# Value side behind the first scores in three attention layers, and a first asking group of one tile in two of them

**Profiler page.** How to read it: one execution, slowest core, us unless ns; L and a number is a source line. 1 busy time by engine, 2 the same in 40 slices (tenths; PEclk the granted TensorE clock), 3 DMA queues, 4 the chain that set the end, 5 groups by cost and what they waited for, 6 DMA issues and landing times.

```text
span 788.7 us, 16492 instructions
## 1 busy us (share of the span) xinstructions
PE 713.7 (90%) x5129; PEld 592.2 (75%) x5129; DVE 532.4 (68%) x1843; ACT 493.1 (63%) x1614; POOL 288.2 (37%) x331
## 2 busy tenths in 40 slices
PE   3999997799979999899998999899999998886797
...
DVE  4688887479787978565458988772242056996675
...
GB/s 262 293 218 243 215 40 79 47 98 111 65 271 81 1 15 5 21 40 83 45 135 10 1 1 1 1 1 1 0 1 1 1 210 4 1 15 29 56 72 47
DMA packets 35142, 55.68 MB, mean 71 GB/s; under 512 B 7072, under 2 KB 26400, under 8 KB 33136
## 3 DMA queue, kind: packets, MB, share of 16 engines
...
## 4 chain that ended last, share of the span: by engine, by line
PE 65%; DVE 19%; ACT 7%; issue 3%; POOL 3%; DMA 2%; SPq 0%; DVEq 0%; ACTq 0%; POOLq 0%
PE bank L1143 11%; PE bank L1105 8%; PE bank L1115 8%; PE bank L1035 7%; PE bank L997 6%; PE bank L1011 4%; PE bank L941 3%; PE bank L986 3%; DVE s_xn L1324 3%; DVE s_total L1379 2%; ACT s_S L1856 2%; PE bank L964 2%; PE bank L1152 2%; POOL xs L2057 2%; PE bank L1095 1%
## 5 line engine op out<-in xcount | busy, mean ns | idle before, releaser
L2026 POOL TENSOR_TENSOR s_S<-s_S,s_inv 128x462 f32<-128x462 f32 (+2 forms) x108 | 99.8, 940 | 124.7 <-DVE s_inv L1382 123.2
L997 PE MATMUL bank<-s_A,s_xTq 128*128 128x308 f32 (+1 forms) x256 | 100.4, 497 | 5.1 <-ACT s_S L1874 2.1
L1035 PE MATMUL bank<-s_VW,s_PT 128*128 128x128 f32 (+2 forms) x800 | 98.6, 278 | 4.9 <-DVE s_x L1409 4.8
L1011 PEld LDWEIGHTS bank<-s_ident,s_S 128*128 128x128 f32 x560 | 68.4, 143 | 46.1 <-issue 22.1
L1035 PEld LDWEIGHTS bank<-s_VW,s_PT 128*128 128x128 f32 (+2 forms) x800 | 94.2, 194 | 5.9 <-DVE s_x L1409 5.5
L1888 ACT ACTIVATE s_PT<-bank 128x512 f32<-128x512 f32 (+2 forms) x160 | 84.9, 559 | 20.7 <-PE bank L1011 20.1
L1011 PE MATMUL bank<-s_ident,s_S 128*128 128x128 f32 x560 | 86.5, 278 | 7.2 <-POOL s_S L2026 5.6
L2057 POOL DMA_INDIRECT xs<-s_xn,s_sli x64 | 61.9, 967 | 80.5 <-DVE s_sli L1485 44.0
L1924 ACT ACTIVATE s_hT<-bank,s_b1T 128x128 f32<-128x128 f32 x184 | 52.3, 370 | 18.5 <-PE bank L1115 16.6
L1856 ACT ACTIVATE s_S<-bank,s_peak 128x77 f32<-128x77 f32 x256 | 58.8, 370 | 5.8 <-DVE s_peak L1345 5.7
L1865 ACT ACTIVATE s_S<-s_S 128x462 f32<-128x462 f32 (+1 forms) x64 | 36.6, 573 | 34.9 <-DVE s_S L1359 29.5
...
...
## 6 DMA issues: line engine op xcount, KB each, us to landing
...
```

What stands on the lines that cost most here:

```text
L997: w = mm(bank[j][:, 0:(g1 - g0) * KEYS], xTq_of(L, n)[:, i % 4, :], A[:, n, g0 * KEYS:g1 * KEYS], start=True, stop=True)
L1011: w = turn(bank[b][:, P * (t - t0):P * (t - t0) + P], S[s][:, P * t:P * t + P], ident)
L1035: w = mm(bank[b][:, 0:P], PT[k][0:m, t, :], VW[0:m, n, t, :], start=t == 0, stop=t == nt - 1)
L2026: p.tensor_tensor(val, val, rep(inv[s][:, h0:h1], KEYS, 2), ALU.mult).then_inc(normed.up(L, i, k), 1)
```

**Old kernel.**

| | us |
|---|---|
| median of 3 runs | 789.03 (787.96 to 790.8) |
| the profiled execution, its time | 790.0 |
| the profiled execution, its span | 788.7 |
| TensorE matmul busy | 713.7 (90%) |
| VectorE busy | 532.4 (68%) |
| ScalarE busy | 493.1 (63%) |
| GpSimd busy | 288.2 (37%) |

**Computes.**

```python
x = x + xattn0(layernorm(x), ctx); x = x + moe_top2(layernorm(x))     # layer 1
x = x + xattn1(layernorm(x), ctx); x = x + moe_top1(layernorm(x))     # layer 2
x = x + xattn2(layernorm(x), ctx); x = x + dense(layernorm(x))        # layer 3
x = x + xattn3(layernorm(x), ctx); x = x + moe_top1(x)                # layer 4

def xattn(x, context):                     # 16 heads of 64 (8 in layer 4)
    q, k, v = heads(x @ Wq), heads(context @ Wk), heads(context @ Wv)
    attn = softmax(q @ k.T * 64 ** -0.5)   # layer 3: masked and clipped
    return merge(attn @ v) @ Wo + bo
```

**Patch.** In layers 2 and 3 the rows are asked for in groups of one, three, four, four and four tiles. In layers 2 to 4 the turns of the value side (but for one piece in layer 2) move behind the first scores and are spread between the scores of later tiles; in layer 4 its folds move too. The turns that stand behind the first scores all use bank 7. VWT gets a place of its own for each layer. In layer 2 VectorE copies the turns of two batches instead of one, in layer 3 of none; in layer 4 it copies all value folds. The load of layer 3's dense weights (L2w) is issued later.

```diff
 Q_GROUPS = {0: [(0, 1), (1, 4), (4, 8), (8, 12), (12, 16)],
-            **{L: [(0, 4), (4, 8), (8, 12), (12, 16)] for L in (1, 2, 3)}}
+            **{L: [(0, 1), (1, 4), (4, 8), (8, 12), (12, 16)] for L in (1, 2)},
+            3: [(0, 4), (4, 8), (8, 12), (12, 16)]}
...
-        even.1.0.0 half.1.0.1 prod.1.0.1 even.1.0.1 fold.1.0.0 fold.1.0.1 fold.1.0.2 fold.1.0.3 fold.1.0.4
-        fold.1.0.5 fold.1.0.6 fold.1.0.7 fold.1.0.8 comb.0.0.0 comb.0.0.1 ln.q.1.0.0 back.0.0.1 back.0.1.0
-        back.0.1.1 fold.1.0.9 fold.1.0.10 fold.1.0.11 fold.1.0.12 fold.1.0.13 fold.1.0.14 ln.q.1.0.1 ln.q.1.0.2
-        ln.q.1.0.3 ln.q.1.0.4 ln.q.1.0.5 ln.q.1.0.6 fold.1.0.15 vwt.1.0.0 ln.q.1.0.7 comb.0.1.0 vwt.1.0.1 vwt.1.0.2
-        vwb.1.0 vwt.1.1.0 vwt.1.1.1 vwt.1.1.2 vwb.1.1 comb.0.1.1 vwt.1.2.0 vwt.1.2.1 vwt.1.2.2 ln.q.1.1.0 ln.q.1.1.1
-        vwb.1.2 vwt.1.3.0 ln.q.1.1.2 vwt.1.3.1 xt.q.1.0 vwt.1.3.2 E.1.0.0 E.1.0.1
-    S.1.0.0
-    S.1.0.1
-    S.1.0.2 E.1.0.2 ln.q.1.1.3
-    S.1.1.0
-    S.1.1.1 norm.1.0.0
-    S.1.1.2
-    S.1.2.0 load.L2v ln.q.1.1.4 E.1.1.0 E.1.1.1 ln.q.1.1.5 ln.q.1.1.6 ln.q.1.1.7
-    S.1.2.1 E.1.1.2 E.1.2.0 norm.1.0.1 norm.1.1.0 vwb.1.3 load.L2w T.1.0.0 xt.q.1.1 E.1.2.1 T.1.0.1 back.0.2.0
+    even.1.0.0 half.1.0.1 prod.1.0.1 even.1.0.1 fold.1.0.0 fold.1.0.1 fold.1.0.2 fold.1.0.3 fold.1.0.4 fold.1.0.5
+        fold.1.0.6 fold.1.0.7 fold.1.0.8 comb.0.0.0 comb.0.0.1 ln.q.1.0.0
+    back.0.0.1 back.0.1.0 back.0.1.1 fold.1.0.9 fold.1.0.10 fold.1.0.11 fold.1.0.12 ln.q.1.0.1 ln.q.1.0.2 ln.q.1.0.3
+        ln.q.1.0.4 ln.q.1.0.5 ln.q.1.0.6 ln.q.1.0.7 fold.1.0.13 fold.1.0.14 fold.1.0.15 xt.q.1.0 comb.0.1.0 vwt.1.0.0
+    comb.0.1.1 ln.q.1.1.0 ln.q.1.1.1 E.1.0.0 ln.q.1.1.2 ln.q.1.1.3 ln.q.1.1.4 ln.q.1.1.5 ln.q.1.1.6 ln.q.1.1.7 E.1.0.1
+    S.1.0.0 vwt.1.0.1
+    S.1.0.1 vwt.1.0.2 vwb.1.0
+    S.1.0.2 E.1.0.2 xt.q.1.1 back.0.2.0 back.0.2.1
+    S.1.1.0 vwt.1.1.0
+    S.1.1.1 norm.1.0.0 vwt.1.1.1
+    S.1.1.2 vwt.1.1.2 vwb.1.1
+    S.1.2.0 comb.0.2.0 comb.0.2.1 ln.q.1.2.0 ln.q.1.2.1 ln.q.1.2.2 ln.q.1.2.3 load.L2v ln.q.1.2.4 E.1.1.0 E.1.1.1
+        ln.q.1.2.5 ln.q.1.2.6 ln.q.1.2.7
+    S.1.2.1 E.1.1.2 E.1.2.0 norm.1.0.1 norm.1.1.0 T.1.0.0 xt.q.1.2 E.1.2.1 T.1.0.1 back.0.3.0
         T.1.0.2
...
+    S.1.3.0 vwt.1.2.0
+    S.1.3.1 vwt.1.2.1
+    S.1.3.2 vwt.1.2.2 vwb.1.2 E.1.3.0 T.1.1.0 T.1.1.1 E.1.3.1 back.0.3.1 O.1.0 E.1.3.2 norm.1.2.0 norm.1.2.1 T.1.1.2
+        comb.0.3.0
...
+    S.1.6.1 vwt.1.3.0 T.1.4.0 E.1.6.0 norm.1.5.0
+    S.1.6.2 vwt.1.3.1 T.1.4.1 E.1.6.1 norm.1.5.1 stat.1.2 norm.1.6.0
+    S.1.7.0 vwt.1.3.2 vwb.1.3 xt.q.1.3 T.1.4.2 O.1.3 E.1.6.2 E.1.7.0 add.1.3 back.0.4.0 stat.1.3 ln.r.1.0.1
...
+    S.1.8.0 load.L2w ln.r.1.0.7 T.1.5.2 O.1.4 E.1.8.0 add.1.4 stat.1.4
...
-        fold.2.0.3 fold.2.0.4 fold.2.0.5 fold.2.0.6 fold.2.0.7 fold.2.0.8 fold.2.0.9 comb.1.0.0 back.1.1.0
-        ln.q.2.0.0 ln.q.2.0.1 fold.2.0.10 fold.2.0.11 fold.2.0.12 fold.2.0.13 ln.q.2.0.2 ln.q.2.0.3 ln.q.2.0.4
-        ln.q.2.0.5 ln.q.2.0.6 ln.q.2.0.7 fold.2.0.14 fold.2.0.15 comb.1.1.0 ln.q.2.1.0 ln.q.2.1.1 vwt.2.0.0
-        vwt.2.0.1 vwt.2.0.2 vwb.2.0 xt.q.2.0 vwt.2.1.0 vwt.2.1.1 vwt.2.1.2 vwb.2.1 vwt.2.2.0 vwt.2.2.1 vwt.2.2.2
-        vwb.2.2 ln.q.2.1.2 vwt.2.3.0 vwt.2.3.1 vwt.2.3.2 vwb.2.3 load.L3v
-    S.2.0.0 E.2.0.0
-    S.2.0.1 E.2.0.1
-    S.2.0.2 E.2.0.2
-    S.2.1.0 ln.q.2.1.3 E.2.1.0 ln.q.2.1.4
-    S.2.1.1 ln.q.2.1.5 E.2.1.1 ln.q.2.1.6 norm.2.0.0 ln.q.2.1.7
-    S.2.1.2 norm.2.0.1 E.2.1.2
-    S.2.2.0 E.2.2.0
-    S.2.2.1 T.2.0.0 E.2.2.1 norm.2.1.0
-    S.2.2.2 T.2.0.1 norm.2.1.1 E.2.2.2
-    S.2.3.0 T.2.0.2 E.2.3.0
-    S.2.3.1 xt.q.2.1 back.1.2.0 T.2.1.0 E.2.3.1 norm.2.2.0
-    S.2.3.2 T.2.1.1 norm.2.2.1 E.2.3.2
+        fold.2.0.3 fold.2.0.4 fold.2.0.5 fold.2.0.6 fold.2.0.7 fold.2.0.8 fold.2.0.9 back.1.1.0
+    comb.1.0.0 ln.q.2.0.0 ln.q.2.0.1 fold.2.0.10 ln.q.2.0.2 ln.q.2.0.3 ln.q.2.0.4 ln.q.2.0.5 ln.q.2.0.6 ln.q.2.0.7
+        comb.1.1.0 fold.2.0.11 fold.2.0.12 xt.q.2.0 fold.2.0.13 fold.2.0.14 fold.2.0.15 ln.q.2.1.0 ln.q.2.1.1
+        back.1.2.0
+        load.L3v
+    S.2.0.0 E.2.0.0 ln.q.2.1.2 ln.q.2.1.3 ln.q.2.1.4 ln.q.2.1.5 ln.q.2.1.6 ln.q.2.1.7 vwt.2.0.0
+    S.2.0.1 E.2.0.1 vwt.2.0.1
+    S.2.0.2 E.2.0.2 vwt.2.0.2 vwb.2.0 xt.q.2.1
+    S.2.1.0 vwt.2.1.0 comb.1.2.0 ln.q.2.2.0 ln.q.2.2.1 ln.q.2.2.2 ln.q.2.2.3 E.2.1.0 ln.q.2.2.4
+    S.2.1.1 vwt.2.1.1 ln.q.2.2.5 E.2.1.1 ln.q.2.2.6 norm.2.0.0 ln.q.2.2.7
+    S.2.1.2 vwt.2.1.2 vwb.2.1 norm.2.0.1 E.2.1.2
+    S.2.2.0 vwt.2.2.0 E.2.2.0
+    S.2.2.1 vwt.2.2.1 T.2.0.0 E.2.2.1 norm.2.1.0
+    S.2.2.2 vwt.2.2.2 vwb.2.2 T.2.0.1 norm.2.1.1 E.2.2.2
+    S.2.3.0 vwt.2.3.0 T.2.0.2 E.2.3.0
+    S.2.3.1 vwt.2.3.1 xt.q.2.2 back.1.3.0 T.2.1.0 E.2.3.1 norm.2.2.0
+    S.2.3.2 vwt.2.3.2 vwb.2.3 T.2.1.1 norm.2.2.1 E.2.3.2
...
-    load.L3b load.L3w ln.q.3.0.5 ln.q.3.0.6 ln.q.3.0.7 half.3.1.0 prod.3.1.0 even.3.1.0 xt.q.3.0 ln.q.3.1.0 ln.q.3.1.1
-        ln.q.3.1.2 fold.3.1.0 fold.3.1.1 fold.3.1.2 fold.3.1.3 ln.q.3.1.3 ln.q.3.1.4 ln.q.3.1.5 ln.q.3.1.6 ln.q.3.1.7
-        fold.3.1.4 fold.3.1.5 fold.3.1.6 fold.3.1.7 half.3.0.0 prod.3.0.0 even.3.0.0 xt.q.3.1 ln.q.3.2.0 ln.q.3.2.1
-        ln.q.3.2.2 fold.3.0.0 fold.3.0.1 fold.3.0.2 fold.3.0.3 ln.q.3.2.3 ln.q.3.2.4 ln.q.3.2.5 ln.q.3.2.6 ln.q.3.2.7
-        fold.3.0.4 fold.3.0.5 fold.3.0.6 fold.3.0.7 vwt.3.0.0 vwt.3.0.1 vwb.3.0 vwt.3.1.0 vwt.3.1.1 vwb.3.1 vwt.3.2.0
-        vwt.3.2.1 vwb.3.2 vwt.3.3.0 vwt.3.3.1 vwb.3.3
+    load.L3b load.L3w ln.q.3.0.5 half.3.1.0 prod.3.1.0 half.3.0.0 prod.3.0.0 even.3.1.0 even.3.0.0
+    ln.q.3.0.6 ln.q.3.0.7 fold.3.1.0 fold.3.1.1 xt.q.3.0 ln.q.3.1.0 ln.q.3.1.1 ln.q.3.1.2 fold.3.1.2 fold.3.1.3
+        ln.q.3.1.3 ln.q.3.1.4 ln.q.3.1.5 ln.q.3.1.6 ln.q.3.1.7 fold.3.1.4 fold.3.1.5 fold.3.1.6 fold.3.1.7 ln.q.3.2.0
+        ln.q.3.2.1 ln.q.3.2.2
     S.3.0.0 E.3.0.0
-    S.3.1.0 E.3.1.0 norm.3.0.0
-    S.3.2.0 E.3.2.0 norm.3.1.0
-    S.3.3.0 T.3.0.0 T.3.0.1 E.3.3.0 norm.3.2.0 xt.q.3.2
+    S.3.1.0 E.3.1.0 fold.3.0.0 fold.3.0.1 norm.3.0.0 fold.3.0.2 fold.3.0.3 xt.q.3.1
+    S.3.2.0 E.3.2.0 fold.3.0.4 fold.3.0.5 norm.3.1.0 fold.3.0.6 fold.3.0.7 ln.q.3.2.3 ln.q.3.2.4 vwt.3.0.0 vwt.3.0.1
+        vwb.3.0 ln.q.3.2.5 ln.q.3.2.6
+    S.3.3.0 T.3.0.0 T.3.0.1 E.3.3.0 norm.3.2.0 ln.q.3.2.7 xt.q.3.2
...
-    S.3.5.0 T.3.2.0 T.3.2.1 O.3.1 E.3.5.0 norm.3.4.0 add.3.1 stat.3.1
+    S.3.5.0 T.3.2.0 T.3.2.1 O.3.1 E.3.5.0 vwt.3.1.0 vwt.3.1.1 vwb.3.1 norm.3.4.0 add.3.1 stat.3.1
...
+    bank_k.update({p: 7 for p in plan if p[0] == "vwt" and plan.index(p) > plan.index(("S", p[1], 0, 0))})
-    bank_k.update({p: p[3] % 4 for p in plan if p[0] == "fold"})
+    bank_k.update({p: p[3] % 4 + 4 * (p[1] == 3 and p[2] == 0) for p in plan if p[0] == "fold"})
...
-    VWT = put("VWT", [P, NB, 16 * KEYS], at=at_s)
+    VWT = {L: put(f"VWT{L}", [P, NB, 16 * KEYS], at=o) for L, o in ((1, at_v - 4 * 4096), (2, at_m), (3, at_v - 4 * 4096))}
...
-        return v == 0 and h % 2 == 0 and h < 8
+        return v == 0 and (L == 3 or h % 2 == 0 and h < 8)
...
-        return (n * len(spans(L)) + q) % 2 == 1 if L == 3 else n == NB - 1
+        return (n * len(spans(L)) + q) % 2 == 1 if L == 3 else L == 1 and n >= 2
...
+    def slot_of(L, v, q):
+        return 2 if (L, v) == (3, 0) else 2 * (q % 2)
...
-        return comb.at(L - 1, i // 4, TOPK[L - 1] - 1)
+        return comb.at(L - 1, asked_of(L, i), TOPK[L - 1] - 1)
...
-                pe.wait_ge(*xt_made.at("q", L, n))
+                g = asked_of(L, i)
+                pe.wait_ge(*xt_made.at("q", L, g))
...
+                    sp.wait_ge(*vwt_sum.at(1, NB - 1, len(spans(1)) - 1))
...
-                rows_of = ys[L][2048 * c + 512 * g:2048 * c + 512 * g + 512, :]
+                t0, t1 = tiles("q", L + 1, g)
+                rows_of = ys[L][2048 * c + P * t0:2048 * c + P * t1, :]
```

More of the change, by code:

```diff
@@ L191 @@
     S.1.4.2 E.1.4.0 E.1.4.1 norm.1.3.0
-    S.1.5.0 T.1.2.1 comb.0.2.1 ln.q.1.2.0 T.1.2.2 norm.1.3.1 ln.q.1.2.1 ln.q.1.2.2 O.1.1 E.1.4.2 E.1.5.0
-    S.1.5.1 add.1.1 T.1.3.0 T.1.3.1 ln.q.1.2.3 ln.q.1.2.4 E.1.5.1 ln.q.1.2.5 E.1.5.2 ln.q.1.2.6 ln.q.1.2.7
+    S.1.5.0 T.1.2.1 comb.0.3.1 ln.q.1.3.0 T.1.2.2 norm.1.3.1 ln.q.1.3.1 ln.q.1.3.2 O.1.1 E.1.4.2 E.1.5.0
+    S.1.5.1 add.1.1 T.1.3.0 T.1.3.1 ln.q.1.3.3 ln.q.1.3.4 E.1.5.1 ln.q.1.3.5 E.1.5.2 ln.q.1.3.6 ln.q.1.3.7
     S.1.5.2 norm.1.4.0 norm.1.4.1
     S.1.6.0 add.1.2 T.1.3.2 O.1.2 stat.1.1
[L196 to L199, removed]
+    S.1.6.1 vwt.1.3.0 T.1.4.0 E.1.6.0 norm.1.5.0
+    S.1.6.2 vwt.1.3.1 T.1.4.1 E.1.6.1 norm.1.5.1 stat.1.2 norm.1.6.0
+    S.1.7.0 vwt.1.3.2 vwb.1.3 xt.q.1.3 T.1.4.2 O.1.3 E.1.6.2 E.1.7.0 add.1.3 back.0.4.0 stat.1.3 ln.r.1.0.1
+    S.1.7.1 ln.r.1.0.2 T.1.5.0 E.1.7.1 ln.r.1.0.3 ln.r.1.0.4 ln.r.1.0.5 ln.r.1.0.6 back.0.4.1 E.1.7.2 T.1.5.1
     S.1.7.2 norm.1.6.1
[L201 to L205, removed]
+    S.1.8.0 load.L2w ln.r.1.0.7 T.1.5.2 O.1.4 E.1.8.0 add.1.4 stat.1.4
+    S.1.8.1 T.1.6.0 comb.0.4.0 E.1.8.1 comb.0.4.1 norm.1.7.0 ln.q.1.4.0
+    S.1.8.2 ln.q.1.4.1 T.1.6.1 ln.q.1.4.2 norm.1.7.1 E.1.8.2
```

(60 more changed lines are left out.)

23 lines of the change are left out of this document (9 added, 14 removed).

**Predicted.** TensorE was taken to bound the kernel around the change, gaining only at three seams: 3.5, 2.0 and 1.5 us in layers 2, 3 and 4, sum 7.0. 789.0 less 7.0 gave 782.0 us, range 776.5 to 788.5.

**After the run.** The kernel now needs 4.3% more time.

The kernel became slower: 823.81 us median (819.1 to 828.09, 10 runs) against 789.92 us (787.05 to 792.22, 10 runs), a ratio of 1.0432 (95% interval 1.0404 to 1.046). The forecast was 782.0 us. The profiled execution took 823.94 us, with a span of 822.6 us against 788.7.

A forecast was written before the change was run, and what follows sets the result against it.

The forecast's parts named there:

- A piece moved in TensorE's order "costs it the same time wherever it stands": In attention, where TensorE is busy 20.00 of 20 us: moving pieces pays only by filling its idle time at three seams.
- The moved value turns fill idle time at the entries of layers 2 and 3: Entering layers 2 and 3: gains of 3.5 of 4.26 us idle, and 2.0 us from gaps of 1.01 and 1.17.
- The first scores need one tile of rows instead of four, and the extra group of rows costs nothing on the bound: At layer 2's seam, part of its 3.5 us; the extra group adds only a small transfer and statistics off the bound.
- Layer 4 gains 1.5 us: Entering layer 4: gaps of 0.52 us before value turns and 1.72 at the third tile's scores, counted as 1.5 us.
- The rival that was named: Layers 2 and 3: half of 24 turns stall 0.52 us, losing 6.2; layer 4 waits 1.72; 791.4 us. Slower had chance 0.10.

**Why the prediction was wrong.**

The forecast was 7 us faster, 782.0 us; the kernel became 34 us slower. **The main cause: small copies that TensorE needs at once were put behind long softmax steps on ScalarE and VectorE, which work in the order of the list; TensorE waited up to 6.08 us for one of them, and its granted clock fell behind such waits.** The longer span of 33.9 us is 20.4 us more idle time of TensorE and 13.5 us more busy time for the same 5129 matmul records. Two edits that change no computation show the cause, for nearly half of the loss: together they took it from 34.1 to 18.3 us. Giving the early value turns of layers 2 and 3 three banks instead of one took the ratio to before from 1.0432 to 1.0283. Letting ScalarE in addition copy the second group's turned rows ahead of two softmax steps took it to 1.0232 (the intervals of these two, 1.0245 to 1.0321 and 1.0203 to 1.026, overlap a little, but in the profiles layer 2 went from 199.9 to 195.4 us and layer 3 from 245.9 to 243.1). Layer 3, which the change had made 7.1 us longer, is then 0.8 us longer than before. What stays is 8.9 us in layer 2 and 9.7 us in layer 4, and which waits make it up is read from the profiles and not shown by an edit.

- *A piece moved in TensorE's order "costs it the same time wherever it stands".* This is the step that failed. It counts TensorE's own work and leaves out the copy that must follow each turn before the bank is free. Ahead of the scores the turns had four banks, and ScalarE and VectorE copied them as they came. Behind the scores they had one bank, and in layer 2 the second turn's copy stood behind six exponentials, which stood behind a row maximum, which stood behind the normalizing of three tiles: 6.08 us of TensorE's time for a copy of 0.62 us. Moving that one softmax step behind the next turn cut the wait to 1.96 us and layer 2 from 205.7 to 200.5 us; the whole kernel's ratio to before was 1.0367 (1.0329 to 1.0404), little below the changed kernel's 1.0432 (1.0404 to 1.046), and the wait for the rows' copy behind it grew from 1.68 to 3.45 us.
- *The moved value turns fill idle time at the entries of layers 2 and 3, worth 3.5 and 2.0 us.* The layers lost 19.2 and 7.1 us. The turns had been filling a gap already, one that the forecast didn't see because it was full. Before, TensorE turned the value side for 4.4 us while VectorE normalized the first rows, and the first score waited only 0.43 us more for their copy. With the turns moved and the groups of four kept, TensorE waited 1.22 us for the rows to be normalized and 3.11 us for their copy at this place, then 3.20 us for the copy of a turn, and layer 2 took 202.1 us instead of 186.4.
- *The first scores need one tile of rows instead of four, and the extra group of rows costs nothing on the bound.* They do need one, and they began 6.0 us sooner in layer 2 (11.6 us into the layer, not 17.6). But the scores of one tile are soon done and the next three tiles weren't ready. With the small first groups kept and all value turns of layers 2 and 3 back ahead of the scores, TensorE waited 4.15 us for their normalizing and 3.23 us for their copy, and the kernel took 801.15 us, a ratio of 1.0146: 8.0 us lost in layer 2 and 5.0 in layer 3. Part of the 4.15 us comes from that kernel's own order, in which VectorE idled for 4.22 us until the last value turns came and added up the three tiles' rows only behind them, so what the extra group costs by itself stays open. With the two edits above TensorE still waits 2.23 us for the three tiles to be normalized. In the whole change the first output of layer 2 came 45.0 us into the layer instead of 32.0.
- *Layer 4 gains 1.5 us.* It lost 7.8 us in the changed kernel's profile, and between 7.0 and 10.0 us in the five other kernels with the same layer 4; with its old order it took 149.8 us, as before (150.3). The waits there are 1.54 and 1.26 us for fold copies on VectorE, 3.27 us for the third group's rows, and up to 2.25 us for a turn's copy. Which of them weighs most wasn't tried.
- *The rival that was named: ScalarE takes the value copies between its exponentials, all turns pass one bank, and the kernel takes 791.4 us.* It named the right mechanism, but priced each wait at 0.52 us, the length of one wait for a copy in layer 4 of the kernel before. The price measured here is the queue ahead of the copy, up to 6.08 us. Neither it nor the forecast had a term for the clock: in the stretch of 13 us that holds the 6.08 us wait and in the next two the granted clock was 0.76, 0.63 and 0.82, where the kernel before had 1.00 throughout, and the two records of a score took 1.91 us instead of 0.94. With matmuls that nobody reads added in that wait the clock was 1.00, 0.87 and 0.87, and layer 2 ended no later (205.8 us against 205.7) although the next value turn came 3.1 us later; the whole kernel, at 822.2 us, wasn't clearly faster. So a lower clock went with the waits, but how much of the loss it is by itself wasn't settled.

Left open: the 8.9 us that layer 2 still loses with the three banks and the earlier copy of the rows. Its profile has waits of 2.23 us for normalized rows and 1.89 us for VectorE's part of a softmax step at the start of the layer's scores, so the work on VectorE between the first and the second group is the likely cause; this was read and not tested.
